# Attention and feed-forward on eight cores: units of 4 heads x 32 rows, 1/rms inside the rotation, plain float32 scores, a reordered head and an output in two halves

## Chip, cores and metric

One Trainium2 chip, all 8 cores, each running the same program on its own rows with no exchange between cores. The metric is the device time of one execution in microseconds (us), that of the slowest core. Engines: PE is TensorE (matrix products), DVE is VectorE, ACT is ScalarE, POOL is GpSimd, and SP is the engine whose queue issues the transfers (DMAs).

## The reference, cut to what matters

```python
# x: (4, 512, 256); 32 query heads, 4 key/value heads, head size 128
xn = layernorm(x)                                  # over the 256 features
q = rope(rms_norm(xn @ Wq) * q_norm_w)             # rms over the 128 of a head
k = rope(rms_norm(xn @ Wk) * k_norm_w);  v = xn @ Wv
scores = q @ k.T / sqrt(128), causal mask
out = softmax(scores) @ v;  attention = out @ Wo
gate, up = qdot(xn, w_gating[0]), qdot(xn, w_gating[1])     # operands rounded to e4m3
ffn = qdot(gelu(gate) * up, w_linear)
result = x + attention + ffn
```

## The kernel before

Two cores share one batch of 512 tokens. A core computes keys and values of all 512 and the queries of 256 rows: of each of the 4 key blocks of 128 tokens its own 64 rows, laid first in the block, so that the score tile of query block i (0 to 3) covers (i+1) x 128 keys.

The 32 heads give 16 units n, one per pair of heads, with 4 score tiles each of 2 heads x 64 rows = 128 partitions by 512, 384, 256 and 128 keys. Queries are projected in 16 pieces u of 4 heads x 128 rows (`q_proj`, L407). The projection and the scores are "three pass" products (L342): both operands are split in a rounded high part and a low remainder in the type float32r, and high x high, high x low and low x high are summed. The high parts are written by ACT (`wq_high` L934, `q_high` L996, `kt_high` L974), the low ones by POOL (`wq_low` L1169) and DVE (`q_low` L733, `kt_low` L707). Score tile 0 (128 keys) is a plain float32 product.

A piece u goes: `q_proj` (PE), `q_squares` (ACT, L983), `q_rotate` (DVE, L711: three multiplications with the rope tables, one of 512 and two of 256 columns) and `q_mean_square` (DVE, L724), then `q_add` (POOL, L1211), `q_transposes` (PE), `q_high`, `q_low`. The rotation works on the unscaled query. 1/rms is made by `q_power` (POOL, L1202) and brought to the partitions of the score tiles by four small transfers per piece (`spread_scales`, L285), which `masked_min` (L748) takes as a scale. In `spread_scales` SP waits for `q_power` and then issues; the loads of Wq, Wo and of the feed-forward weights stand behind it in the same queue.

A unit n goes: `scores` (L434), `masked_min` (DVE: scale, mask, minimum), `softmax_exp` (ACT, L1011), `inverse` (DVE, L766), `normalise` (POOL, L1217; on DVE for the last unit), `transposes` (PE, L461), `pT_copy` (ACT), `weighted_values` (PE, L487), `oT_copy` (ACT), `out_proj` (PE, L503) into `bank_y`. The feed-forward weights are rounded beside this in 12 pieces (`wf_exponent` and `wf_magic` on DVE, `wf_add` on POOL L1224, `wf_round` on DVE), one per stage; the feed-forward products (`ffn_gate`) stand in stages 9 to 14, with `gate_argument` on POOL (L1228).

The order of every engine is written out by hand: a head of single calls, then stages t (`body(t)` and `late_body(t)`), in each of which an engine works on units t+1, t and t-1. On PE (L597):

```python
scores(t + 1, 3); transposes(t, 0); scores(t + 1, 2); scores(t + 1, 0)
transposes(t, 1); q_transposes(t + 3); weighted_values(t - 1)
scores(t + 1, 1); transposes(t, 2); q_proj(t + 5)
part(middle.get(t)); out_proj(t - 1); part(end.get(t))
```

In `q_proj`, `q_rope` (the end of `q_rotate`) frees the one bank that the projections share. In the head, `x_copy(1)` on DVE (L842), on which half of the first key projection waits, stands behind `norm_weights` and `mask_copy`, which wait for the rope tables. The output is added and written in one piece at the end (L821 to L831, L336).

## Time and profile before

| what | value |
|---|---|
| time, median of 2 runs | 202.26 us (201.47 to 203.04) |
| profiled execution, its own time | 199.94 us |
| span of its slowest core (core 5) | 198.0 us (others 193.8 to 197.4) |
| mean granted TensorE clock of the cores | 0.965 to 0.982 |
| busy on core 5: PE, PE weight load | 172.6 us (87%), 139.5 us (70%) |
| busy on core 5: DVE, ACT, POOL | 138.3 us, 128.4 us, 134.0 us (65% to 70%) |
| chain that ended last, by engine | PE 49%, POOL 10%, ACT 6%, DVE 6%, issue 4%, DMA 3% |
| bytes moved | 14.54 MB, 73 GB/s on the mean |

The span runs from the first to the last instruction of the slowest core; 1.94 us of the execution's own time lie outside it. Busy times are sums of instructions, so engines overlap. The granted clock is the share of full TensorE speed.

### The profile page before, as it was taken

The numbers are of one execution on the slowest core, as the hardware profiler recorded it, in microseconds if no ns is written. First come the engines' busy times: TensorE is split into PE (matmuls) and PEld (weight loads), VectorE is DVE, ScalarE is ACT, GpSimd is POOL, SyncE is SP. The second block draws the span as 40 slices with busy tenths as digits, with TensorE's granted clock in tenths as the row PEclk, the third lists the DMA queues.
The fourth block names the chain that finished last, engine by engine and source line by source line (L and its number), as shares of the span: only waits on it lengthen the run. The fifth ranks groups of instructions, "written<-read, shape, count | busy, mean of one in ns | idle before, by whom it ended". The sixth has DMA issues, their size and how long they took to land.

```text
span 198.0 us, 3539 instructions; the slowest of 8 cores (193.8 to 198.0 us)
## 1 busy us (share of the span) xinstructions
PE 172.6 (87%) x965; PEld 139.5 (70%) x965; DVE 138.3 (70%) x371; ACT 128.4 (65%) x459; POOL 134.0 (68%) x149
## 2 busy tenths in 40 slices
PE   7723999779689499999999899999999979799993
PEld 2422899579568378878887778878888758478762
DVE  2546432454778499888699999887676998976412
ACT  2233374399958496977798487967788667468520
POOL 0339588069897798987979998787488866550300
PEclk9985699999999999999999999999999999999999
DMA  5993891400004500415051401511040005100001
GB/s 124 231 296 118 228 208 45 96 14 4 0 2 85 128 2 3 127 34 162 0 159 12 151 12 46 123 37 56 7 154 0 0 5 152 60 0 3 0 0 53
DMA packets 10882, 14.54 MB, mean 73 GB/s; under 512 B 5744, under 2 KB 6640, under 8 KB 10864
## 3 DMA queue, kind: packets, MB, share of 16 engines
q1 hardware_dynamic: 10864, 14.33, 27.2%
q8 instruction: 8, 0.13, 0.3%
q14 instruction: 10, 0.08, 0.2%
HBM read 14.02 MB, written 0.26 MB: 72 GB/s over the span
## 4 chain that ended last, share of the span: by engine, by line
PE 49%; POOL 10%; ACT 6%; DVE 6%; issue 4%; DMA 3%; SPq 1%; DVEq 0%; ACTq 0%; POOLq 0%
PE bank_o L500 14%; PE bank_y L514 9%; PE bank_t L484 6%; DMA wq_raw<-in_wq 3%; PE bank_m L431 3%; PE bank_s L345 2%; PE bank_s L344 2%; PE bank_s L343 2%; POOL probs L1222 2%; ACT probs L1016 2%; PE bank_q L345 2%; PE bank_q L343 2%; PE bank_q L344 2%; POOL wf_raw L1226 2%; ACT q_square L993 2%
## 5 line engine op out<-in xcount | busy, mean ns | idle before, releaser
L762 DVE CUSTOM_DVE_ANT_0 probs<-bank_s,maskf,q_scale 128x512 f32<-128x512 f32 (+2 forms) x64 | 33.2, 547 | 16.9 <-PE bank_s L345 9.3
L1016 ACT ACTIVATE probs<-probs,exp_bias 128x512 f32<-128x512 f32 (+2 forms) x64 | 35.9, 563 | 13.2 <-DVE exp_bias L762 13.1
L1222 POOL TENSOR_SCALAR probs<-probs,inv_sum 128x512 f32<-128x512 f32 (+3 forms) x60 | 35.6, 601 | 8.0 <-DVE inv_sum L771 8.0
L500 PE MATMUL bank_o<-pT,v_sb 128*128 128x512 f32 (+3 forms) x128 | 37.2, 434 | 0.0
L1028 ACT ACTIVATE pT<-bank_t 128x512 f32<-128x512 f32 (+1 forms) x48 | 25.5, 532 | 17.1 <-PE bank_t L484 17.1
L500 PEld LDWEIGHTS bank_o<-pT,v_sb 128*128 128x128 f32 x128 | 23.1, 190 | 12.8 <-issue 7.6
L514 PE MATMUL bank_y<-wo_sb,oT 128*128 128x256 f32 x128 | 30.6, 382 | 1.2 <-ACT oT L1040 1.2
L484 PE MATMUL bank_t<-given,probs 128*128 128x128 f32 x160 | 25.8, 273 | 3.0 <-POOL probs L1222 2.9
L1215 POOL TENSOR_TENSOR rope_a<-rope_a,rope_b 128x512 f32<-128x512 f32 x16 | 20.7, 1291 | 10.7 <-DVE rope_b L674 10.6
L514 PEld LDWEIGHTS bank_y<-wo_sb,oT 128*128 128x128 f32 x128 | 23.4, 190 | 5.0 <-issue 1.9
L1171 POOL TENSOR_TENSOR wq_lo<-wq_raw,wq_hi 128x512 fp32r<-128x512 f32 x16 | 20.8, 1306 | 7.6 <-ACT wq_hi L940 7.6
L484 PEld LDWEIGHTS bank_t<-given,probs 128*128 128x128 f32 x160 | 19.5, 140 | 6.2 <-POOL probs L1222 2.6
L343 PE MATMUL bank_s<-kt_hi,q_hi 128*128 128x512 f32 (+2 forms) x48 | 20.9, 436 | 2.6 <-DVE exp_bias L762 2.6
L1226 POOL TENSOR_TENSOR wf_raw<-wf_raw,wf_pow 128x512 f32<-128x512 f32 x12 | 18.8, 1565 | 6.4 <-DVE wf_pow L788 6.4
L993 ACT ACTIVATE q_square<-bank_q 128x128 bf16<-128x128 f32 x56 | 14.6, 279 | 4.5 <-PE bank_q L345 4.5
L343 PE MATMUL bank_q<-wq_hi,xq_hi 128*128 128x512 f32 x28 | 12.7, 453 | 5.0 <-issue 3.3
L1209 POOL TENSOR_TENSOR q_rstd<-q_meansq,neg_half 128x4 f32<-128x4 f32 x16 | 16.6, 1039 | 0.0
L345 PE MATMUL bank_s<-kt_hi,q_lo 128*128 128x512 f32 (+2 forms) x48 | 16.3, 341 | 0.0
L344 PE MATMUL bank_s<-kt_lo,q_hi 128*128 128x512 f32 (+2 forms) x48 | 16.2, 338 | 0.0
L1040 ACT ACTIVATE oT<-bank_o 128x256 f32<-128x256 f32 x32 | 10.5, 383 | 7.1 <-PE bank_o L500 7.1
L940 ACT ACTIVATE wq_hi<-wq_raw 128x512 fp32r<-128x512 f32 x16 | 10.0, 624 | 5.8 <-DMA wq_raw<-in_wq 5.8
L741 DVE TENSOR_TENSOR q_lo<-bank_m,q_hi 128x256 fp32r<-128x256 f32 x24 | 9.3, 415 | 5.5 <-ACT q_hi L1008 5.5
(119 smaller groups left out, 368.3 us busy)
## 6 DMA issues: line engine op xcount, KB each, us to landing
wq_raw<-in_wq SPq DMA_DIRECT2D x8, 512.0 KB, 6.0
wo_sb<-in_wo SPq DMA_DIRECT2D x8, 512.0 KB, 4.5
wf_raw<-in_wf SPq DMA_DIRECT2D x12, 256.0 KB, 4.0
q_scale<-q_rstd SPq DMA_DIRECT2D x64, 0.5 KB, 1.8
x_sb<-in_x SPq DMA_DIRECT2D x2, 256.0 KB, 3.8
wv_sb<-in_wv SPq DMA_DIRECT2D x1, 512.0 KB, 10.1
given<-in_tables SPq DMA_DIRECT2D x1, 384.0 KB, 9.2
wk_sb<-in_wk SPq DMA_DIRECT2D x1, 384.0 KB, 8.9
```

The source lines that it names most:

```text
L343: pe.matmul(bank_ap, a_hi, b_hi, start=first, stop=False)
L344: pe.matmul(bank_ap, a_hi, b_lo, start=False, stop=False)
L345: return pe.matmul(bank_ap, a_lo, b_hi, start=False, stop=last)
L484: mm = pe.transpose(bank[:, to:to + P], probs[:, n % 2, first:first + P], idf)
L500: mm = pe.matmul(bank_o[:, j * P:NB * P], v_sb[:, j, g], p_keys(r, j), start=(j == 0), stop=(j == NB - 1))
L514: mm = pe.matmul(bank_y[:, c * C:(c + 1) * C], oT[:, n % 2, h, c * P:(c + 1) * P], wo_sb[:, k % 2, (2 * n + h) % WOC], start=(n == 0 and h ...
L762: dve.tensor_tensor_reduce(probs[:, r, tri(i)], bank_s[i % 2][:, part_of_bank(i)], maskf[:, S - w:S], scale=q_scale[:, q % 3, i // 2, s:s ...
L1016: act.activation(p, p, ACT.Exp, bias=exp_bias[:, n % 2, i:i + 1], scale=-1.0, accum_out=row_sum[:, n % 2, i:i + 1]).then_inc(exp_done[i], 1)
L1028: act.activation(p_blocks(n % 2, kind), src, ACT.Copy).then_inc(pT_done[kind], 1)
L1171: pool.tensor_tensor(wq_lo[:, q % 2, c], wq_raw[:, q % 2, c], wq_hi[:, q % 2, c].bitcast(F32), ALU.subtract).then_inc(wq_lo_done, 1)
L1222: pool.tensor_scalar(p, p, inv_sum[:, n % 2, i:i + 1], 1.0, ALU.mult, ALU.mult).then_inc(probs_ready[i], 1)
L1226: pool.tensor_tensor(wf_raw[:, i % WFR], wf_raw[:, i % WFR], wf_pow[:, i % 2], ALU.add).then_inc(wf_sum, 1)
```

## The change

Query rows are now 8 groups of 32 instead of 4 of 64. A unit n is 4 heads x 32 rows per key block, one piece u feeds one unit, and even units skip the last 64 keys of each tile (`width`), whose part of `probs` is zeroed once. Scores are one plain float32 product each, so `q_high`, `q_low`, `kt_high` and `kt_low` become single copies (`q_copy`, `kt_copy`); so is the first pair of query projections. `q_rotate` takes 1/rms as a scalar in 8 multiplications of 128 columns (2 per head), and `spread_scales` and the scale of `masked_min` are gone; the same holds for the keys (`k_rotate`), where `k_scale` goes. `q_mean_square` is a reduction over two columns, one of which holds the epsilon. The rope tables are made on DVE instead of POOL, the first `q_add` too. The head is reordered on all engines, and two transfers of it are issued from ACT. Output projections come one stage later; the last `out_proj`, the sum and the write are done by halves of the rows. Cut to its core:

```diff
+    LATE, LAST = 13, NP - 1
...
+        def width(n, i):
+            return (i + 1) * P - (G2 if n % 2 == 0 else 0)
...
+                if q == 2:
+                    sp.wait_ge(q_ready, RT)
+                elif q > 2:
+                    sp.wait_ge(wq_lo_done, CC * (q - 2))
                 sp.dma_start(wq_raw[:, q % 2], wq[:, q]).then_inc(wq_in[q % 2], 16)
...
-            def spread_scales(u):
...
-                for h in range(2):
-                    for a in range(2):
-                        sp.dma_start(q_scale[h * R0:(h + 1) * R0, q % 3, c, 2 * a:2 * a + 2],
-                                     q_rstd[a * R0:(a + 1) * R0, k, 2 * h:2 * h + 2]).then_inc(q_scaled[k], 16)
...
+            sp.dma_start(x_sb[:, 0:2], x[:, 0:2]).then_inc(x_in[0], 16)
             sp.dma_start(given[:, 0:D], tables[:, 0:D]).then_inc(ident_in, 16)
-            sp.dma_start(wk_sb[:, 0], wk[:, 0]).then_inc(wk_in[0], 16)
+            sp.dma_start(given[:, D:7 * D], tables[:, D:7 * D]).then_inc(tables_in[0], 16)
             load_wq(0)
-            sp.dma_start(given[:, D:7 * D], tables[:, D:7 * D]).then_inc(tables_in[0], 16)
...
+            sp.dma_start(given[:, 7 * D:9 * D + G2], tables[:, 7 * D:9 * D + G2]).then_inc(tables_in[1], 16)
...
             load_wf(0)
+            load_wq(2)
             load_wf(1)
-            load_wq(2)
+            load_wo(0)
             load_wf(2)
+            load_wq(3)
             load_wf(3)
-            load_wo(0)
             load_wo(1)
...
-            spread_scales(0)
-            spread_scales(1)
-            load_wq(3)
-            spread_scales(2)
-            spread_scales(3)
-            spread_scales(4)
-            load_wq(4)
...
+            for t in range(NP):
...
+            for c in range(RT):
+                sp.wait_ge(ffn_added, 1 + c)
+                sp.wait_ge(y_added, 1 + c)
+                sp.dma_start(out_rows[:, c], y_sb[:, c]).then_inc(y_out, 16)
+            sp.wait_ge(y_out, 32)
...
+                if q == 0:
+                    pe.wait_ge(wq_in[0], 16)
+                    pe.wait_ge(xq_done, 2)
+                    for k in range(CC):
+                        mm = pe.matmul(q_bank(u)[:], xq[:, k, c * P:(c + 1) * P], wq_raw[:, 0, k], start=(k == 0), stop=(k == CC - 1))
+                    mm.then_inc(q_ready, 1)
...
-                if i == 0:
-                    mm = pe.matmul(bank[:, part_of_bank(0)], q0[:, q % 2, 2 * pair:2 * pair + 2].rearrange("p h r -> p (h r)"), kt0[:, g],
-                                   start=True, stop=True)
-                else:
-                    a_hi, a_lo = (t[:, q % 2, i, 2 * pair:2 * pair + 2].rearrange("p h r -> p (h r)") for t in (q_hi, q_lo))
-                    mm = three_pass(bank[:, 0:w], a_hi, a_lo, kt_hi[:, g, 0:w], kt_lo[:, g, 0:w], True, True)
+                mm = pe.matmul(bank, qT[:, n % 2, i].rearrange("p h r -> p (h r)"), kt[:, g, 0:w], start=True, stop=True)
...
+                elif n == NP - 1:
+                    pe.wait_ge(y_added, 1)
...
             q_proj(0)
             q_proj(1)
             v_proj(0)
+            k_transposes(0)
+            v_proj(1)
+            q_transposes(0)
             k_proj(1)
-            k_transposes(0)
-            q_transposes(0)
-            v_proj(1)
-            q_transposes(1)
-            v_proj(2)
             scores(0, 3)
             scores(0, 2)
             scores(0, 0)
+            v_proj(2)
+            q_transposes(1)
             q_proj(2)
-            q_proj(3)
             scores(0, 1)
             k_proj(2)
             scores(1, 3)
-            v_proj(3)
-            k_proj(3)
-            q_transposes(2)
-            transposes(0, 0)
             scores(1, 2)
             scores(1, 0)
+            q_proj(3)
+            k_transposes(1)
+            v_proj(3)
+            scores(1, 1)
+            transposes(0, 0)
+            q_transposes(2)
+            k_proj(3)
             transposes(0, 1)
+            transposes(0, 2)
             q_proj(4)
-            scores(1, 1)
-            q_transposes(3)
-            transposes(0, 2)
-            q_proj(5)
             def body(t):
                 scores(t + 1, 3)
                 scores(t + 1, 2)
                 scores(t + 1, 0)
                 transposes(t, 1)
-                q_transposes(t + 3)
                 weighted_values(t - 1)
+                q_transposes(t + 2)
                 scores(t + 1, 1)
                 transposes(t, 2)
-                q_proj(t + 5)
+                out_proj(t - 2)
                 part(middle.get(t))
-                out_proj(t - 1)
+                q_proj(t + 4)
                 part(end.get(t))
...
+            n = NP - 1
+            weighted_values(n - 1)
+            transposes(n, 0)
+            transposes(n, 1)
+            out_proj(n - 2)
+            transposes(n, 2)
+            ffn_down(0)
+            ffn_down(1)
+            weighted_values(n)
+            out_proj(n - 1)
+            out_proj(n)
...
-                dve.wait_ge(q_sq, u + 1)
+                    dve.wait_ge(q_tables_made, 1)
+                dve.wait_ge(q_pow, u + 1)
...
-                rotate(rope_a[:, u % 2], rope_b[:, u % 2], heads_of(q_bank(u)[:]), cq[:, u % RT], sq[:, u % RT]).then_inc(q_rope, 1)
+                for h in range(HU):
+                    at = slice(h * D, (h + 1) * D)
+                    src, rstd = q_bank(u)[:, at], q_rstd[:, u % 2, h:h + 1]
+                    dve.scalar_tensor_tensor(rope_a[:, u % 2, at], src, rstd, cq[:, u % RT], ALU.mult, ALU.mult)
+                    op = dve.scalar_tensor_tensor(halves(rope_b[:, u % 2, at]), swapped(src), rstd, halves(sq[:, u % RT]),
+                                                  ALU.mult, ALU.mult)
+                op.then_inc(q_rope, 1)
...
+            def first_q_add():
+                dve.wait_ge(q_rope, 1)
+                dve.tensor_tensor(rope_a[:, 0], rope_a[:, 0], rope_b[:, 0], ALU.add).then_inc(q_added, 1)
...
-                dve.tensor_scalar(q_meansq[:, u % 2], q_sumsq[:, u % 2], RMS_EPS * D, None, ALU.add).then_inc(q_ms, 1)
-            def q_low(u):
...
-                    op = dve.tensor_tensor(q_lo[:, u // RT % 2, i], src[:, i - first], q_hi[:, u // RT % 2, i].bitcast(F32), ALU.subtract)
-                op.then_inc(q_lo_done, 1)
+                dve.tensor_reduce(q_meansq[:, u % 2], q_sumsq[:, u % 2], AXIS.X, ALU.add).then_inc(q_ms, 1)
...
                     dve.wait_ge(pT_ready[(1, 2, 1, 0)[i]], n - 1)
-                s = 2 * (i % 2) + n % 2
-                dve.tensor_tensor_reduce(probs[:, r, tri(i)], bank_s[i % 2][:, part_of_bank(i)], maskf[:, S - w:S],
-                                         scale=q_scale[:, q % 3, i // 2, s:s + 1], scalar=NO_MIN, op0=ALU.add, op1=ALU.min,
-                                         accum_out=exp_bias[:, r, i:i + 1]).then_inc(min_done[i], 1)
-            def inverse(n, tiles):
+                dve.tensor_tensor_reduce(probs[:, r, cols(n, i)], bank_s[i % 2][:, part_of_bank(n, i)], maskf[:, S - w:S],
+                                         scale=1.0, scalar=NO_MIN, op0=ALU.add, op1=ALU.min,
+                                         accum_out=exp_bias[:, r, column(i)]).then_inc(min_done[i], 1)
...
-            norm_weights()
-            mask_copy()
             x_copy(1)
-            xq_low(0)
-            xq_low(1)
+            key_tables()
+            dve.wait_ge(eps_made, 2)
+            k_mean_square(0)
+            query_tables()
             k_rotate(0)
-            k_mean_square(0)
+            q_mean_square(0)
             first_k_add()
             q_rotate(0)
+            first_q_add()
+            q_mean_square(1)
+            mask_copy()
             q_rotate(1)
-            q_mean_square(0)
-            q_mean_square(1)
-            q_low(0)
-            kt_low(0)
-            q_low(1)
+            k_mean_square(1)
+            xq_low()
             masked_min(0, 3)
             masked_min(0, 2)
             masked_min(0, 0)
...
             def body(t):
+                q_mean_square(t + 3)
                 masked_min(t + 1, 3)
+                q_rotate(t + 3)
                 masked_min(t + 1, 2)
-                q_rotate(t + 4)
-                q_low(t + 3)
-                inverse(t + 1, slice(2, 4))
-                masked_min(t + 1, 1)
                 masked_min(t + 1, 0)
                 if t in wf_at:
                     wf_exponent(wf_at[t])
+                inverse(t + 1, 0)
+                masked_min(t + 1, 1)
+                if t in wf_at:
                     wf_magic(wf_at[t])
                 if t - 1 in wf_at:
                     wf_round(wf_at[t - 1])
-                q_mean_square(t + 4)
-                inverse(t + 1, slice(0, 2))
+                inverse(t + 1, 1)
...
                     k_mean_square(keys_at[t])
-                for g in parts_at("T", t):
-                    kt_low(g)
                 if t - 1 in keys_at:
-                    k_scale(keys_at[t - 1])
+                    k_rotate(keys_at[t - 1])
...
-            add_ffn()
-            add_attention()
+            add_attention(0)
+            add_ffn(0)
+            add_ffn(1)
+            dve.wait_ge(ffn_added, 2)
+            add_attention(1)
...
+                if u >= 2:
+                    for i in range(NB):
+                        act.wait_ge(scores_ready[i], u - 1)
+                src = bank_m[:].rearrange("p (h i r) -> p i h r", h=HU, r=G)
+                act.activation(qT[:, u % 2], src, ACT.Copy).then_inc(q_copied, 1)
...
             def body(t):
-                q_add(t + 4)
+                q_add(t + 3)
+                normalise(t + 1, 3)
                 normalise(t + 1, 2)
-                normalise(t + 1, 3)
+                normalise(t + 1, 0)
                 if t in wf_at:
                     wf_add(wf_at[t])
+                normalise(t + 1, 1)
                 for k in parts_at("G", t - 1):
                     gate_argument(k)
-                normalise(t + 1, 0)
-                q_power(t + 4)
-                if (t + 7) // 2 < NQ:
-                    wq_low((t + 7) // 2, (t + 7) % 2)
-                normalise(t + 1, 1)
                 if t in keys_at:
                     k_power(keys_at[t])
-                    k_add(keys_at[t])
+                q_power(t + 4)
+                if (t + 6) // 2 < NQ:
+                    wq_low((t + 6) // 2, (t + 6) % 2)
+                if t - 1 in keys_at:
+                    k_add(keys_at[t - 1])
```

## Rows read from the trace of the kernel before

**Rows 1.** The page, part 1: busy time, share and instructions of each engine

```profile
PE 172.6 (87%) x965; PEld 139.5 (70%) x965; DVE 138.3 (70%) x371; ACT 128.4 (65%) x459; POOL 134.0 (68%) x149
```

**Rows 2.** Windows: stretch and length, busy time per engine, PEclk, DMA share, GB/s

```profile
10.00:23.80 13.80, 6.78 (x20) 5.54 (x21) 7.13 (x13) 4.58 (x20) 9.55 (x11) 0.63 0.71 207
37.00:50.30 13.30, 11.19 (x86) 10.57 (x86) 7.68 (x28) 11.74 (x46) 8.97 (x10) 1.00 0.18 42
50.30:70.00 19.70, 14.23 (x80) 11.54 (x79) 13.78 (x42) 13.89 (x65) 16.57 (x19) 1.00 0.27 54
70.00:150.00 80.00, 79.22 (x438) 65.11 (x438) 68.61 (x181) 62.06 (x232) 68.67 (x74) 1.00 0.24 67
150.00:190.00 40.00, 36.32 (x203) 28.44 (x202) 31.20 (x80) 25.87 (x72) 20.29 (x25) 1.00 0.10 27
```

**Rows 3.** Chain that ended last, one stage: start, length, engine, output, line

```profile
121.25 0.24 PE bank_s L345
...
122.66 0.44 PE bank_t L484 x4
...
123.54 2.16 PE bank_o L500 x8
...
129.85 0.23 PE bank_s L345
```

**Rows 4.** Timeline of the head: start, length, instruction, idle time before and releaser

```profile
11.40 0.63 ACT L940 ACTIVATE wq_hi<-wq_raw 128x512 fp32r<-128x512 f32 x1 [2.25 <-DMA wq_raw<-in_wq]
...
12.31 0.50 DVE L667 TENSOR_SCALAR norm_w<-given 128x128 f32<-128x128 f32 x3 [4.00 <-DMA given<-in_tables]
...
19.10 0.77 PE L343 MATMUL bank_q<-wq_hi,xq_hi 128*128 128x512 f32 x1 [3.33 <-issue]
...
37.19 0.75 DVE L762 CUSTOM_DVE_ANT_0 probs<-bank_s,maskf,q_scale 128x512 f32<-128x512 f32 x1 [5.06 <-DMA q_scale<-q_rstd]
...
38.52 1.95 PE L377 MATMUL bank_t<-wk_sb,xT 128*128 128x128 f32 x16
...
53.61 0.39 PE L343 MATMUL bank_s<-kt_hi,q_hi 128*128 128x512 f32 x1
```

**Rows 5.** Chain that ended last, between 60 and 68 us

```profile
60.57 6.61 DMA wq_raw<-in_wq
```

**Rows 6.** Timeline of DVE in one stage

```profile
123.25 0.69 DVE L671 TENSOR_TENSOR rope_a<-bank_q,cq 128x512 f32<-128x512 f32 x1
123.85 0.75 DVE L674 TENSOR_TENSOR rope_b<-bank_q,sq 128x256 f32<-128x256 f32 x2
124.51 0.75 DVE L741 TENSOR_TENSOR q_lo<-bank_m,q_hi 128x256 fp32r<-128x256 f32 x2
...
126.50 0.35 DVE L762 CUSTOM_DVE_ANT_0 probs<-bank_s,maskf,q_scale 128x128 f32<-128x128 f32 x1
...
126.77 0.70 DVE L783 TENSOR_SCALAR wf_pow<-wf_raw 128x512 uint32<-128x512 uint32 x1
...
128.45 1.24 DVE L731 TENSOR_SCALAR q_meansq<-q_sumsq 128x4 f32<-128x4 f32 x1
```

**Rows 7.** Timeline of POOL in the same stage

```profile
124.68 1.28 POOL L1215 TENSOR_TENSOR rope_a<-rope_a,rope_b 128x512 f32<-128x512 f32 x1 [0.39 <-DVE rope_b L674]
125.94 1.25 POOL L1222 TENSOR_SCALAR probs<-probs,inv_sum 128x384 f32<-128x384 f32 x2
128.02 1.65 POOL L1226 TENSOR_TENSOR wf_raw<-wf_raw,wf_pow 128x512 f32<-128x512 f32 x1 [0.83 <-DVE wf_pow L788]
129.86 0.37 POOL L1222 TENSOR_SCALAR probs<-probs,inv_sum 128x128 f32<-128x128 f32 x1 [0.19 <-DVE inv_sum L771]
130.19 1.02 POOL L1209 TENSOR_TENSOR q_rstd<-q_meansq,neg_half 128x4 f32<-128x4 f32 x1
```

**Rows 8.** Timeline of the tail, last output projection

```profile
192.71 1.97 PE L514 MATMUL bank_y<-wo_sb,oT 128*128 128x256 f32 x8 [0.40 <-ACT oT L1040]
```

**Rows 9.** Chain that ended last, its last piece

```profile
194.72 0.69 DVE y_sb L831
```

577 lines of the change are left out of this document (256 added, 321 removed).

## Prediction

> **What bounds the kernel now.** I read the busy times first. PE is busy for 172.6 us, 87% of the span, and no other engine for more than 70% [rows 1]: PE sets the pace unless a chain of waits crosses it. Windows show where it does. From 70 to 150 us PE is busy for 79.22 of 80 us at full clock: nothing is to be had there but PE's own work. The loss lies elsewhere: 7.0 of 13.8 us idle in 10:23.8, with the granted clock down to 0.63; 2.1 us in 37:50.3; 5.5 us in 50.3:70; 3.7 us in 150:190 [rows 2].
>
> The chain that ended last gives a stage of the middle: from one pass of the 512-key tile to the same pass of the next unit, 121.25 to 129.85, are 8.60 us [rows 3]. In it, a three-pass instruction of 512 columns takes 0.233 us (0.455 ns a column), four block transposes 0.44 us (0.11 each), and the 8 instructions of `weighted_values` 2.16 us. Those are two instructions for each of 4 products of 512, 384, 256 and 128 columns, 2560 columns in all: 0.844 ns a column and instruction, so 1.69 ns for a column of a plain float32 product. A stage adds up to scores 1152 x 3 x 0.455 ns + 0.22 = 1.79, ten transposes 1.10, four for the queries 0.44, values 2.16, `q_proj` 6 x 0.233 = 1.40, `out_proj` 8 x 256 x 0.844 ns = 1.73: 8.62 us, which is the 8.60 seen.
>
> The rest explains the losses. In the head Wq lands by 11.40 and the tables by 12.31; DVE waits 4.00 us for the tables with `x_copy(1)` behind, and the first `q_proj` starts at 19.10; the first `masked_min` waits 5.06 us for its scale and starts at 37.19; stage 1 begins at 53.61 [rows 4]. At 60.57 a Wq load that stood in SP's queue behind `spread_scales` takes 6.61 us of the chain [rows 5].
>
> **The change on PE.** Scores of an even unit have 448+320+192+64 = 1024 columns, 1.73 us; of an odd one 1280, 2.16 us. The mean of 1.94 is 0.15 more than 1.79: plain float32 is no gain on PE, the cut width only pays for it, +2.4 us over 16 units. The bounds are +2.4 and +5 us, if the narrow tiles pay the weight load. I take the lower, as the products of 128 columns in `bank_o` follow the same rate. The first two `q_proj` cost 2 x 4 x 0.43 = 3.46 instead of 2.80. A stage is then 8.77 us.
>
> **The head.** `x_copy(1)` no longer waits for the tables, so the first key projection ends at about 11 us. The tables now go ahead of Wq: they take its landing (11.4) and Wq theirs (12.3). `q_proj(0)` waits for nothing else, as it needs no high and low parts, and starts at 12.3 instead of 19.10. From there PE's list to stage 1 holds two plain projections (3.46), seven key or value projections of 1.95 [rows 4] (13.7), three `q_proj` (4.2), eight score tiles (3.9) and 30 block transposes (3.3): 28.6 us. Waits in it, laid out by hand with the durations of [rows 6, 7]: 0.4 for the first `q_add` (tables on DVE to 12.4, k 1/rms to 13.7, k rotation to 15.9, q 1/rms to 17.1, rotation to 19.4, add to 20.0) and 0.8 for `k_transposes(1)`. Stage 1 starts at 12.3+28.6+1.2 = 42.1 us. Before it was 53.61, with one `q_proj` (1.4) more done: 10.1 us of real gain. It holds the whole removal of `spread_scales`, the rounding of Wq off the path, and the slow clock: before, PE was idle for 7.0 us of 10:23.8 and granted 0.63 on the mean, between its two levels of 1.2 and 2.4 GHz; now it rests for 1.3 us only, and I take the full clock.
>
> **DVE and POOL.** `q_rotate` was one operation of 512 and two of 256 columns, 123.25 to 124.51 = 1.3 us [rows 6]. Eight new ones of 128 columns with a scalar per partition, from PSUM, are not in the trace. The nearest is the 128-column `masked_min`, also from PSUM and with such a scalar: next start 0.27 us later, though its own length is 0.35. Bounds: 8 x 0.20 = 1.6 (the 256-column pitch of 0.33 less 128 columns) and 8 x 0.415 = 3.3 (one L674 in full). I take 8 x 0.27 = 2.2 us. `q_low` (0.6) and the scalars of four `masked_min` (0.3) go, and `q_mean_square`, four numbers that take 1.24 us beside a POOL operation [rows 6], becomes a reduction of some 0.2. DVE's sum per stage falls slightly, so as an engine it doesn't bind.
>
> The order does. The rotation now waits for `q_power`, which stands last on POOL behind the previous unit's `normalise`, and these wait on DVE behind the previous rotation. Counted from the end of a rotation: `masked_min` 2 and 0 (0.6); `wf_exponent`, held up by `q_add` until 1.3 as `q_mean_square` is above, to 1.7; `inverse` to 1.9; three `normalise` (1.25 for two [rows 7], with 0.37, and 0.4 lost to `wf_magic`) to 4.0; `wf_add` 1.65 to 5.65; `normalise` to 6.05; `q_power` 1.02 to 7.1; rotation 2.2: 9.3 us. This closed loop is 0.5 us longer than PE's 8.77. I take it as the stage.
>
> The Trainium skill speaks against such small operations ("VectorE: DVE Perf Modes", section on the TRN2 errata): each pays a fixed cost, so tiles should have 512 elements or more, and its formula (N+151)/0.96 gives 290 ns for 128. By it the rotation is 2.3 instead of 2.2 us, and the sum 1.1 us more. The 512-column operation here takes 0.69 us, which agrees.
>
> **The sum.** Stage 1 has no `out_proj`. In it POOL ends the `q_add` before at 44.3, `q_power` follows to 45.3 and the rotation ends at 47.6. Eleven more rotations at 9.3 give 149.9; `k_power` comes into the loop twice (1.0 each), `k_rotate` on DVE twice (0.5 each), `gate_argument` twice (a multiply and an add of POOL, 1.9 each): +6.8, so the last rotation ends at 156.7. That is in stage 12. PE takes over when tile 0 of unit 13 is normalised, 4.0 later: 160.7. To the end of stage 13: 0.44+2.16+0.44+0.33+0.22+1.73 = 5.3, 166.0; stage 14: 7.2, 173.2; tail: values twice 4.32, transposes 1.1, `out_proj` three times 5.2, `ffn_down` 16 x 0.11 = 1.8: 12.4, 185.6, and 0.5 because the last `out_proj` waits for DVE to read the other half of its bank: 186.1. Before, `oT_copy` stood alone (0.40 idle [rows 8]) and the sum of 0.69 at 194.72 was followed by 2.6 us to the end of the span [rows 9]; by halves the sum is 0.4 and the write 2.5. The span is 189.0 us against 198.0, the profiled execution 190.9 against 199.94. The two runs of before have a median 1.2% above their profiled one; the same factor gives 193.2, and I say 193.
>
> **The rivals.**
> PE stays the bound: `wf_exponent` slips in before `q_add`, and the loop closes in 8.8. For it: POOL had 0.39+0.83+0.19 us of gaps in the stage [rows 7]. Against: the rotation had none of these waits before. Nine stages x 0.5 and part of the gate stages fall away, some 5 us: 188.
> The head is slow: the clock falls in 12.3 to 23 after all (0.63 in 10:23.8 [rows 2]), and 5 us of the list run at half rate: 198. Against: the pause is 1.3 us, where 7.0 us of that window were idle.
> The change doesn't do what it says for SP's queue: the Wq loads are freed of `spread_scales`, but now wait for `wq_lo_done` of the round before last, and a landing of 6.6 us [rows 5] is met again in stage 2 or 3: 3 us, 196.
> The other side: the rotation is priced by length, 8 x 0.415 = 3.3 us. The loop is then 10.4, 1.1 more in 11 stages, 12 us: 205. It loses against before from 3.1 us a rotation on. Against: back-to-back DVE operations of 512 columns start 0.60 apart, not 0.69 [rows 6].
>
> **How the numbers follow.** Forecast 193 (190 to 196): 0.52. PE bound 188: 0.20. Slow head 198: 0.13. SP's queue 196: 0.06. Dear rotation 205: 0.09. The range 186 to 200.5 takes in all but the last and the tails, and also the +2.6 us of scores at the upper bound. About 2% is what a measurement of this kernel can tell: faster means under 198.2. Forecast, PE bound and SP's queue give 0.50+0.20+0.04, the slow head half of its share: 0.80. Above 206.3 lies less than half of the dear rotation: 0.04. The rest is 0.16.
>
> **What would show it.** Right: `q_proj(0)` at 12 to 13 us, stage 1 at 41 to 44, rotations of 2.1 to 2.4 us, stages of 9.2 to 9.4 in the middle with POOL and DVE in the chain and PE idle 0.5 a stage, no wait on Wq, scores of 1.7 and 2.2 us. Wrong: stages of 8.8 (PE the bound) or over 10; a clock under 1.0 after 13 us; a rotation that waits long for `q_power` in stages without `wf_add`.

## The result, and the profile after

| | before | after |
|---|---|---|
| time, median | 201.48 us (42 runs) | 203.32 us (43 runs) |
| ratio to before | | 1.0114 (95% interval 1.0092 to 1.0136) |
| profiled execution, span | 199.94, 198.0 us | 201.56, 199.8 us |

The numbers of before are those of the longer comparison. The forecast was 193 us, faster; the change makes no difference of 2%, and is 1.1% slower. Since one die runs slower in part of the executions and a ratio leaves those out, e7, e9, e10, e11 and e12 below have no ratio that I use (e7, e11 and e12 have one undisturbed time each, 196.04, 194.05 and 194.03 us), and for them I compare cores within the profiles.

The page of after, slowest core (core 2): busy times, PE's granted clock in tenths over 40 slices of the span, and the chain that ended last.

```profile
PE 177.6 (89%) x913; PEld 131.4 (66%) x913; DVE 135.2 (68%) x440; ACT 121.9 (61%) x418; POOL 124.5 (62%) x142
...
PEclk9969999999999999999999999999999997999999
...
DVE 34%; POOL 27%; PE 19%; issue 11%; ACT 5%; DMA 3%; DVEq 0%; ACTq 0%; POOLq 0%
```

DVE and POOL, 16% of the chain before, are now 61% of it: PE waits for them. Where, the windows of the late part show first (columns as in [rows 2]):

```profile
160.90:183.70 22.80, 17.31 (x82) 12.02 (x80) 17.88 (x46) 13.37 (x37) 12.32 (x14) 0.93 0.08 24
183.70:199.80 16.10, 12.78 (x66) 9.67 (x66) 4.73 (x14) 3.75 (x8) 0.00 (x0) 1.00 0.06 18
```

PE is idle for 5.5 of 22.8 us behind the last rotation, where the whole of 150:190 lost 3.7 [rows 2], and its granted clock is 0.93 there: it fell to 1.2 GHz in the head (the digit 6 of PEclk) and once more here (the digit 7). The head, timeline of core 2 and then of core 1:

```profile
5.89 0.75 DVE L641 BATCH_NORM_STATS2 bn<-x_sb 128x6 f32<-128x256 f32 x2 [4.25 <-DMA x_sb<-in_x]
...
9.06 0.63 PE L352 MATMUL bank_o<-given,x_sb 128*128 128x128 f32 x4 [2.15 <-DVE x_sb L654]
...
10.47 3.63 PE L377 MATMUL bank_t<-wk_sb,xT 128*128 128x128 f32 x16
...
13.89 1.52 PE L414 MATMUL bank_q<-wq_raw,xq 128*128 128x512 f32 x3
...
45.42 0.91 PE L451 MATMUL bank_s<-kt,qT 128*128 128x448 f32 x2
```

```profile
4.15 0.75 DVE L641 BATCH_NORM_STATS2 bn<-x_sb 128x6 f32<-128x256 f32 x2 [2.51 <-DMA x_sb<-in_x]
...
8.73 2.11 PE L377 MATMUL bank_t<-wk_sb,xT 128*128 128x128 f32 x16
...
10.67 1.88 PE L414 MATMUL bank_q<-wq_raw,xq 128*128 128x512 f32 x4
...
42.14 0.91 PE L451 MATMUL bank_s<-kt,qT 128*128 128x448 f32 x2
```

Same program, same execution: on core 1 the first half of x is there at 4.15 us and stage 1 starts at 42.14 (forecast 42.1); on core 2 x comes 1.74 us later, PE pauses for 2.15 us, the first key projection takes 3.63 instead of 2.11, and stage 1 starts 3.28 us later. Stage 1 began at 53.61 before [rows 4], so the gain of the head is there, 8.2 us between the slowest cores; core 1 is 11.5 us ahead of the old slowest core.

A stage of the middle on core 1, DVE and POOL, from one rotation's end to the next rotation:

```profile
76.60 0.34 DVE L726 SCALAR_TENSOR_TENSOR rope_b<-bank_q,q_rstd,sq 128x128 f32<-128x128 f32 x1
...
77.54 1.04 DVE L782 TENSOR_SCALAR wf_pow<-wf_raw 128x512 uint32<-128x512 uint32 x1
78.67 0.18 DVE L770 RECIPROCAL inv_sum<-row_sum 128x3 f32<-128x3 f32 x1
...
78.95 2.29 POOL L1188 TENSOR_SCALAR probs<-probs,inv_sum 128x512 f32<-128x512 f32 x3 [0.65 <-DVE inv_sum L770]
...
81.21 1.26 POOL L1192 TENSOR_TENSOR wf_raw<-wf_raw,wf_pow 128x512 f32<-128x512 f32 x1
...
82.46 0.47 POOL L1188 TENSOR_SCALAR probs<-probs,inv_sum 128x256 f32<-128x256 f32 x1
82.90 1.01 POOL L1175 TENSOR_TENSOR q_rstd<-q_meansq,neg_half 128x4 f32<-128x4 f32 x1
...
83.95 0.35 DVE L725 SCALAR_TENSOR_TENSOR rope_a<-bank_q,q_rstd,cq 128x128 f32<-128x128 f32 x1 [1.25 <-POOL q_rstd L1175]
```

That is the closed loop of the forecast: to inverse 1.7, to normalise 0.3, three of them 2.26, `wf_add` 1.25, the fourth 0.44, `q_power` 1.05, and with the rotation of 2.15 some 9.2 us, against 8.60 before [rows 3]. Between the starts of `q_power` on core 1 lie 9.0 and 9.2 us in stages 3 and 4, 9.8 and 10.6 in 5 and 6 (keys), 9.0, 9.2 and 9.5 in 7 to 9, 11.6 and 11.9 in 10 and 11 (`gate_argument`).

### The profile page after: what moved, and what is told of

The parts are those of the page before. It is cut to its first block, busy times and chain, and to the rows that moved or that the text cites. A ratio compares the mean times of both kernels' runs of the same rounds, so it can differ in the third digit from the quotient of the medians.

```text
span 199.8 us, 3362 instructions; the slowest of 8 cores (196.8 to 199.8 us)
## 1 busy us (share of the span) xinstructions
PE 177.6 (89%) x913; PEld 131.4 (66%) x913; DVE 135.2 (68%) x440; ACT 121.9 (61%) x418; POOL 124.5 (62%) x142
## 4 chain that ended last, share of the span: by engine, by line
DVE 34%; POOL 27%; PE 19%; issue 11%; ACT 5%; DMA 3%; DVEq 0%; ACTq 0%; POOLq 0%
POOL probs L1188 10%; POOL q_rstd L1175 7%; DVE rope_b L726 6%; DVE rope_a L725 6%; DVE wf_pow L782 5%; DVE probs L758 4%; PE bank_o L495 4%; POOL wf_raw L1192 4%; PE bank_s L451 3%; PE bank_y L510 3%; PE bank_t L377 3%; DMA x_sb<-in_x 3%; ACT probs L999 2%; DVE k_b L703 2%; PE bank_t L478 2%
## 5 line engine op out<-in xcount | busy, mean ns | idle before, releaser
L999 ACT ACTIVATE probs<-probs,exp_bias 128x448 f32<-128x448 f32 (+3 forms) x64 | 34.0, 532 | 35.8 <-DVE exp_bias L758 35.8
L1188 POOL TENSOR_SCALAR probs<-probs,inv_sum 128x448 f32<-128x448 f32 (+7 forms) x60 | 39.3, 667 | 16.4 <-DVE inv_sum L770 16.4
L451 PE MATMUL bank_s<-kt,qT 128*128 128x320 f32 (+7 forms) x128 | 40.6, 422 | 4.4 <-DVE exp_bias L758 4.4
L725 DVE SCALAR_TENSOR_TENSOR rope_a<-bank_q,q_rstd,cq 128x128 f32<-128x128 f32 x56 | 19.3, 345 | 15.9 <-POOL q_rstd L1175 15.9
L758 DVE CUSTOM_DVE_ANT_0 probs<-bank_s,maskf 128x448 f32<-128x448 f32 (+3 forms) x64 | 27.5, 451 | 3.4 <-PE bank_s L451 3.1
L451 PEld LDWEIGHTS bank_s<-kt,qT 128*128 128x128 f32 x128 | 21.2, 192 | 12.2 <-issue 8.4
L726 DVE SCALAR_TENSOR_TENSOR rope_b<-bank_q,q_rstd,sq 128x128 f32<-128x128 f32 x56 | 19.2, 343 | 0.0
L992 ACT ACTIVATE qT<-bank_m 128x512 f32<-128x512 f32 x16 | 9.5, 596 | 10.6 <-PE bank_m L434 10.6
L782 DVE TENSOR_SCALAR wf_pow<-wf_raw 128x512 uint32<-128x512 uint32 x12 | 13.6, 1136 | 0.0
L999 ACT ACTIVATION_READ_ACCUMULATOR probs<-probs,exp_bias 128x1 f32 x64 | 12.1, 189 | 0.0
```

The lines of the kernel that those rows point to most:

```text
L451: mm = pe.matmul(bank, qT[:, n % 2, i].rearrange("p h r -> p (h r)"), kt[:, g, 0:w], start=True, stop=True)
L725: dve.scalar_tensor_tensor(rope_a[:, u % 2, at], src, rstd, cq[:, u % RT], ALU.mult, ALU.mult)
L726: op = dve.scalar_tensor_tensor(halves(rope_b[:, u % 2, at]), swapped(src), rstd, halves(sq[:, u % RT]), ALU.mult, ALU.mult)
L758: dve.tensor_tensor_reduce(probs[:, r, cols(n, i)], bank_s[i % 2][:, part_of_bank(n, i)], maskf[:, S - w:S], scale=1.0, scalar=NO_MIN, op0 ...
L999: act.activation(p, p, ACT.Exp, bias=exp_bias[:, n % 2, column(i)], scale=-1.0, accum_out=row_sum[:, n % 2, column(i)]).then_inc(exp_done[ ...
L1188: pool.tensor_scalar(p, p, inv_sum[:, n % 2, column(i)], 1.0, ALU.mult, ALU.mult).then_inc(probs_ready[i], 1)
```

## The experiments

One early core of each profile (x there by 4.5 us), read off its timeline, in us. The time between the last rotation and the end of PE depends on TensorE's granted clock too. So the next two columns give it for all cores of the profile, with the number of cores: those on which the clock held (1.00 on the mean of this stretch) and those on which it fell to 1.2 GHz in it (a mean of 0.95, or 0.91 where the time is 37.5 or more).

| version | last rotation ends | PE ends | between | between, clock held | between, clock fell | ratio to before (95%) |
|---|---|---|---|---|---|---|
| after (core 1) | 157.64 | 194.16 | 36.5 | 35.9 (1) | 36.2 to 36.5 (6), 37.5 (1) | 1.0114 |
| e1 (core 2) | 158.29 | 194.83 | 36.5 | | 36.3 to 36.5 (4), 37.5 to 37.7 (4) | 1.0122 (1.0071 to 1.0173) |
| e2 (core 3) | 152.96 | 189.32 | 36.4 | 35.9 to 36.0 (3) | 36.3 to 36.5 (5) | 0.9778 (0.9693 to 0.9864) |
| e3 (core 1) | 151.84 | 187.84 | 36.0 | 36.0 (5) | 36.6 to 36.7 (2), 37.9 (1) | 0.9686 (0.9604 to 0.9767) |
| e4 (core 3) | 157.90 | 193.77 | 35.9 | 35.9 (8) | | 1.0020 (0.9976 to 1.0065) |
| e5 (core 2) | 158.06 | 194.29 | 36.2 | | 36.2 to 36.6 (7), 37.7 (1) | 0.9956 (0.9906 to 1.0005) |
| e6 (core 3) | 158.85 | 199.06 | 40.2 | | 39.1 to 40.3 (8, mean 0.96) | 1.0271 (1.0205 to 1.0337) |
| e7 (core 4) | 153.94 | 189.28 | 35.3 | 35.0 to 35.4 (5), 36.0 (1), 36.9 (1) | 36.7 (1) | |
| e9 (core 3) | 157.12 | 191.63 | 34.5 | 33.2 (3) | 34.5 to 34.9 (5) | |
| e10 (core 1) | 158.38 | 194.92 | 36.5 | | 36.2 to 36.6 (6), 37.5 to 37.7 (2) | |
| e11 (core 1) | 152.84 | 188.77 | 35.9 | 35.9 (cores 0, 1, 4 and 5) | | |
| e12 (core 3) | 153.34 | 186.65 | 33.3 | 33.3 (8) | | |
| e13 (core 1) | 158.30 | 194.16 | 35.9 | 34.3 (1) | 35.5 to 35.9 (7) | 1.0073 (1.0021 to 1.0126) |
| e14 (core 3) | 158.53 | 193.80 | 35.3 | 34.2 to 34.3 (4) | 34.2 (1), 35.3 (3) | 0.9988 (0.9937 to 1.0039) |
| e15 (core 0) | 153.26 | 186.56 | 33.3 | 33.3 (8) | | 0.9550 (0.9482 to 0.9617) |

All start from the kernel after the change, but e8. A ratio says by how much two kernels differ where the slowest core decides; a row of this table, what an edit does on a core with x in time.

**x (e1, e5, e8).** e1:

```diff
             sp.dma_start(x_sb[:, 0:2], x[:, 0:2]).then_inc(x_in[0], 16)
+            sp.dma_start(x_sb[:, 2:NB], x[:, 2:NB]).then_inc(x_in[1], 16)
...
-            act.dma_start(x_sb[:, 2:NB], x[:, 2:NB]).then_inc(x_in[1], 16)
```

> The second half of x is issued on SP right behind the first, ahead of the identity, as before the change; ACT's queue keeps only the first quarter of wk. Theory (the late landing of x moved the whole head): the first bn_stats starts at about 4.2 us instead of 5.89, x_transposes at 7.4 instead of 9.06, PE's pause after the warm-up is 0.6 us instead of 2.15, so the granted clock does not fall and the first key projection takes about 2 us instead of 3.6. Then q_proj(0) starts at about 12.3 (when Wq has landed), stage 1 at 43 to 44 instead of 45.4, and the time falls by 1.5 to 3 us: about 0.997 to 1.004 of before, where the changed kernel has 1.011. Rival (transfers share the same DMA engines, and Wq and the tables set the start anyway): x lands no earlier or q_proj(0) starts at 13.9 as now, time within 0.5 us of the changed kernel.

The rival held: no gain. On core 1 of e1 it is even later:

```profile
7.04 0.75 DVE L642 BATCH_NORM_STATS2 bn<-x_sb 128x6 f32<-128x256 f32 x2 [5.40 <-DMA x_sb<-in_x]
```

Over its cores this start runs from 3.81 to 7.04 us. Which half goes first isn't it; a transfer of ACT's (wk) was left. e5 takes that away as well:

```diff
             sp.dma_start(given[:, 0:D], tables[:, 0:D]).then_inc(ident_in, 16)
+            sp.dma_start(wk_sb[:, 0], wk[:, 0]).then_inc(wk_in[0], 16)
...
-            act.dma_start(wk_sb[:, 0], wk[:, 0]).then_inc(wk_in[0], 16)
```

> Both halves of x, the identity and the first quarter of wk are issued from SP, in that order, then the rope tables and Wq; ACT issues no transfer any more. In the five profiles of versions with an ACT transfer so far, the first bn_stats starts anywhere from 3.81 to 7.04 us, another time on each core, and the slowest core is always one of the late ones; in the profile of the kernel before, all eight cores start it at 3.90 to 4.76. Theory (a second queue issuing at the same moment as the first is what makes x late): all eight cores start bn_stats before 4.9 us, the spans of the cores lie within 2 us of each other, and the time falls by 1.5 to 3 us: 0.997 to 1.004 of before. Rival (the size and order of what follows x in the queue, 384 KB of tables at once, delays it on some cores): starts still spread to 6 us or more and the time stays within 0.7 us of the changed kernel.

The latest of its eight cores, core 4:

```profile
4.58 0.75 DVE L643 BATCH_NORM_STATS2 bn<-x_sb 128x6 f32<-128x256 f32 x2 [2.94 <-DMA x_sb<-in_x]
```

All start at 3.73 to 4.58, the spans are 196.4 to 198.6 us, and the ratio goes from 1.0114 to 0.9956: 1.6%, 3.2 us. e8 is the counterproof, in the kernel before:

```diff
-            sp.dma_start(wk_sb[:, 0], wk[:, 0]).then_inc(wk_in[0], 16)
...
+            act.dma_start(wk_sb[:, 0], wk[:, 0]).then_inc(wk_in[0], 16)
```

> The kernel before, with the first quarter of wk issued from ACT at the start instead of from SP as its fourth transfer. Theory (second queue makes x late): the first bn_stats, which in the kernel before starts at 3.90 to 4.76 us, now starts at over 5 us on two or more of the eight cores. Its time moves less than that of the changed kernel would, because its head waits for Wq, tables and the scales at 37 us anyway: 0 to +1 us. Rival (the order behind x): bn_stats stays under 4.9 us on all cores and the time is unchanged.

Six of eight cores now start at over 5 us (core 7 below), and the ratio is 0.9977 (0.9930 to 1.0024): there the late x costs nothing, as its head waits for tables and scales in any case [rows 4]. Its first query projection starts at 18.3 to 19.5 us, where the kernel before has 17.4 to 19.4. The change took that slack away and brought the late x in.

```profile
6.80 0.75 DVE L635 BATCH_NORM_STATS2 bn<-x_sb 128x6 f32<-128x256 f32 x2 [5.27 <-DMA x_sb<-in_x]
```

A late x is not the only way to a slow head. On four cores of e7, e11 and e12, which issue everything from SP, x is there in time (3.57 to 4.28 us) but Wq isn't: PE waits 1.9 to 3.2 us for it, the clock falls, and stage 1 starts at 45.2 to 47.6 us. Core 4 of e12, where the other seven are at 42.0 to 42.4:

```profile
13.02 3.35 PE L416 MATMUL bank_q<-wq_raw,xq 128*128 128x512 f32 x4 [2.17 <-DMA wq_raw<-in_wq]
```

**The closed loop (e2, e3, e10).** e2, on POOL:

```diff
                 normalise(t + 1, 0)
-                if t in wf_at:
-                    wf_add(wf_at[t])
                 normalise(t + 1, 1)
...
                 q_power(t + 4)
+                if t in wf_at:
+                    wf_add(wf_at[t])
```

> On POOL wf_add moves from ahead of the last normalise of a stage to behind q_power; nothing else. Theory (the closed loop rotation, normalise, wf_add, normalise, q_power, rotation sets the stage at 9.16 us): q_power comes 1.3 us earlier, the loop is then about 7.9 us and shorter than PE's list, so PE sets the stage: 8.75 to 8.85 us from one q_power to the next in the middle stages, DVE's wait for q_power under 3 us in all instead of 18, the last rotations 3 to 4.5 us earlier and the time about 3 to 4 us less (0.990 to 0.997 of before), unless the feed-forward stages eat it. Rival (the stage is set by PE and by the price of its plain float32 products, and the waits of DVE are slack): stages stay at 9.1 to 9.2 and the time within 0.5 us of the changed kernel.

The last rotation ends 4.7 us earlier on a core with x at the same time, and PE is 48% of the chain again. On core 1:

```profile
80.51 0.16 DVE L741 TENSOR_REDUCE q_meansq<-q_sumsq 128x4 f32<-128x8 f32 x1 [1.36 <-ACT q_square L980]
...
80.75 1.02 POOL L1175 TENSOR_TENSOR q_rstd<-q_meansq,neg_half 128x4 f32<-128x4 f32 x1 [0.51 <-DVE q_meansq L741]
```

`q_power` waits for `q_mean_square`, that for ACT and so for PE's projection: PE paces. Stages 3 and 7 take 8.6 us, and 4, 5 and 8 take 9.2 to 9.3, with a key part in them, so stages 3 and 7 gained only 0.3, 4 and 8 nothing, and stage 9 lost 0.7; the gain came from stages 1, 2, 5, 6, 10 and 11 (0.9, 1.0, 0.5, 0.7, 1.2 and 0.6). The mechanism was as expected, the sizes were not: stages of 8.75 to 8.85 everywhere were wrong, the last rotation came 4.7 us earlier instead of 3 to 4.5, and the ratio fell to 0.9778, where 0.990 was the lowest expected.

e3 takes the wait itself away; the queries' 1/rms is left out of the result:

```diff
-                dve.wait_ge(q_pow, u + 1)
...
-                    src, rstd = q_bank(u)[:, at], q_rstd[:, u % 2, h:h + 1]
+                    src, rstd = q_bank(u)[:, at], neg_half[:, h:h + 1]
```

> The rotation of the queries multiplies by a constant instead of 1/rms and no longer waits for q_power; q_power itself is still computed. The 1/rms of the queries is left out of the result. Theory (closed loop): this cuts the loop wholly, stages fall to PE's 8.77 us, some 0.4 x 9 us in the plain stages and some of the 0.9 to 2 us more in the gate and key stages; 4 to 7 us off (0.977 to 0.992 of before). If it gives clearly more than the move of wf_add behind q_power, the difference is what the wait still costs in the key and gate stages. Rival (something else on DVE or POOL is late in its place, q_add or the normalise): stages over 9.0 us, less than 2 us off.

The last rotation ends 5.8 us earlier, 1.1 more than in e2 (0.35 of it already in the head): at least four fifths of what the wait costs came through `wf_add`. The ratio of 0.9686 is below the 0.977 to 0.992 expected. e10 tests the other term that I had put into the loop:

```diff
                 masked_min(t + 1, 3)
+                if t in wf_at:
+                    wf_exponent(wf_at[t])
                 q_rotate(t + 3)
                 masked_min(t + 1, 2)
                 masked_min(t + 1, 0)
-                if t in wf_at:
-                    wf_exponent(wf_at[t])
```

> On DVE wf_exponent moves from ahead of inverse to ahead of q_rotate, into the wait for q_power; wf_add stays where it is in the changed kernel. Theory (closed loop, each term of which counts): wf_exponent's 1.1 us fall out of the stretch from the rotation to inverse, the wait of DVE for q_power shrinks by the same, but ACT's three softmax_exp of the same stretch then end last, so the loop closes 0.3 to 0.6 us earlier: 8.8 to 8.9 us where it is 9.16, the last rotation 3 to 4 us earlier, the kernel 2.5 to 4 us less (0.992 to 0.999 of before). Rival (only POOL's operations set the loop): nothing, 9.16 stays.

The rival held: nothing gained. In the same stage of e10 on core 1,

```profile
76.85 0.34 DVE L726 SCALAR_TENSOR_TENSOR rope_b<-bank_q,q_rstd,sq 128x128 f32<-128x128 f32 x1
...
78.92 0.18 DVE L770 RECIPROCAL inv_sum<-row_sum 128x3 f32<-128x3 f32 x1 [1.05 <-ACT probs L999]
```

`inverse` starts 2.07 us behind the last part of the rotation with `wf_exponent` gone, as it did with it (76.60 to 78.67): two `softmax_exp` of ACT end there. `wf_exponent` lay beside them and was no term of the loop.

**The late stages (e4, e6, e9, e13, e14).** Stage 12 of after, core 2:

```profile
160.81 0.60 PE L522 MATMUL bank_m<-x,wg 128*128 128x256 fp8e4 x4
...
163.75 0.61 ACT L1048 ACTIVATE gate_t<-gate_b 128x512 f32<-128x512 bf16 x1
...
164.27 0.58 ACT L1034 ACTIVATE up_b<-bank_m 128x512 bf16<-128x512 f32 x1
...
164.90 1.04 PE L522 MATMUL bank_m<-x,wg 128*128 128x256 fp8e4 x4 [3.49 <-ACT up_b L1034]
```

PE has filled `bank_m` by 161.4 and waits for its copy, which stands on ACT behind `softmax_exp(13, 1)` and `gate_square`. e4 moves the copies (`part_copy`), in stages 9 to 11 likewise ahead of `gate_square`:

```diff
+                if t == LATE - 1:
+                    part_copy(middle.get(t))
                 softmax_exp(t + 1, 1)
```

> On ACT the copy of a feed-forward product out of bank_m stands ahead of gate_square in stages 9 to 11, and in stage 12 ahead of the last softmax_exp too; nothing else. Theory (PE's 5.9 us of waits ahead of ffn_gate parts, 3.49 of them in stage 12, are waits for copies queued behind other work of ACT): the wait of 3.49 becomes 1.5 to 2.0, the waits of 1.2 become 0.5, and the start of stage 14 comes 2 to 3 us earlier, with the same gain at the end. Rival (in these stages the chain through DVE's and POOL's act, wf and gate parts is as late): PE's wait moves from ffn_gate to the transposes that follow, and the time changes by less than 0.7 us.

On like cores the rival held: PE ends 0.4 us earlier. In e4 on core 1 the wait is 1.90, but then:

```profile
164.37 0.61 PE L522 MATMUL bank_m<-x,wg 128*128 128x256 fp8e4 x4 [1.90 <-ACT up_b L1034]
...
164.82 0.92 PE L451 MATMUL bank_s<-kt,qT 128*128 128x448 f32 x2
...
167.00 1.24 DVE L806 TENSOR_SCALAR act_magic<-act_b 128x512 uint16<-128x512 uint16 x1
...
169.59 1.26 DVE L817 TENSOR_TENSOR act<-act_b,act_magic 128x512 bf16<-128x512 bf16 x1
170.77 0.61 DVE L758 CUSTOM_DVE_ANT_0 probs<-bank_s,maskf 128x448 f32<-128x448 f32 x1
```

The scores of unit 14 are written by 165.7, and `masked_min` takes them at 170.77, behind the six operations on a feed-forward block. What e4 does gain is the clock: it holds on all eight cores, and 35.9 us is what the one core of the changed kernel has on which it held. That also goes some way to explain why the ratio fell by 0.9%, more than the core of the table shows, as the clock falls for twice as long on core 7 of the changed kernel (37.5 us). e6 moves the six operations, in all stages: `act_first` to behind `masked_min(t + 1, 0)`, `act_second` to behind `inverse(t + 1, 0)`, ahead of `masked_min(t + 1, 1)`; `gate_tanh` of the late stages stands behind the first `softmax_exp`.

```diff
                 masked_min(t + 1, 0)
+                for k in parts_at("U", t - 2):
+                    for part in range(3):
+                        act_first(k, part)
...
                 inverse(t + 1, 0)
+                for k in parts_at("U", t - 2):
+                    for part in range(3):
+                        act_second(k, part)
                 masked_min(t + 1, 1)
```

> On DVE the six operations on a feed-forward block (act_first, act_second), which stand at the end of a stage ahead of the next q_mean_square and masked_min, move into the waits of the same stage: act_first behind the third masked_min, act_second behind the first inverse; on ACT gate_tanh of the late stages stands two softmax_exp earlier for it. Theory (in stages 11 to 14 these operations, 3.9 to 5.3 us beside POOL, hold back masked_min for scores that have long been there): masked_min(14, 3) and masked_min(15, 3) start within 1.5 us of their scores instead of some 5; the time from the last rotation to the end of PE falls from 36.2-36.5 us to 32-34 and the time of the kernel by 2.5 to 5 us (0.987 to 0.999 of before). Rival (the same work of DVE is only late in another place, inverse and normalise, or PE waits for ffn copies instead): less than 1 us.

Both theories missed: PE ends 4.9 us later. The fourth `masked_min` now comes late, with it the last `softmax_exp`, and behind that on ACT the copy for which PE waits (core 1; the first line is for the last section):

```profile
162.80 0.29 DVE L806 TENSOR_SCALAR act_magic<-act_b 128x512 uint16<-128x512 uint16 x1
...
164.24 0.85 DVE L814 TENSOR_TENSOR act_b<-act_b,act_magic 128x512 bf16<-128x512 bf16 x1
165.12 0.69 DVE L817 TENSOR_TENSOR act<-act_b,act_magic 128x512 bf16<-128x512 bf16 x1
165.74 0.41 DVE L758 CUSTOM_DVE_ANT_0 probs<-bank_s,maskf 128x256 f32<-128x256 f32 x1
166.19 0.51 ACT L1001 ACTIVATE probs<-probs,exp_bias 128x256 f32<-128x256 f32 x1 [2.19 <-DVE exp_bias L758]
...
167.85 1.03 PE L522 MATMUL bank_m<-x,wg 128*128 128x256 fp8e4 x4 [3.40 <-ACT up_b L1036]
```

e9 prices them in their old place: `act_b` times up and the rounding are done for 8 of 512 columns only, and the last operation multiplies `act_b` by itself.

```diff
-                    dve.tensor_tensor(act_b[:], act_b[:], up_b[:, k % 3], ALU.mult).then_inc(act_prod, 1)
+                    dve.tensor_tensor(act_b[:, 0:8], act_b[:, 0:8], up_b[:, k % 3, 0:8], ALU.mult).then_inc(act_prod, 1)
```

> The six operations of DVE on a feed-forward block stay in their place, at the end of a stage, but four of them work on 8 of 512 columns and the last multiplies act_b by itself: the product with up and the rounding of the activation are left out of the result for the rest. Theory (these operations, 3.9 to 5.3 us in a row beside POOL, stand ahead of the next q_mean_square and masked_min in stages 11 to 14 and set the late stages): they shrink to 2 to 2.5 us, 1/rms of the last piece comes 1.5 to 2.5 us earlier after that of the piece before (10.9 to 11.7 us), the time from the last rotation to the end of PE falls from 36.2-36.5 to 32-34 us, and the kernel gains 4 to 6 us against the changed one (0.981 to 0.992 of before). Rival (other waits are just as late there: ACT's copies, inverse and normalise): 35.5 us or more, and under 1.5 us in all.

Where the clock holds (cores 0, 2 and 5), the theory is met: 33.2 us, against 35.9 in the changed kernel. Where it falls, 36.5 becomes 34.5 to 34.9. So the operations cost 1.6 to 2.7 us there; `q_power` of the last piece follows in 11.2 instead of 11.9 us. What a fall costs, cores 3 and 0 of this profile show, with the same wait of PE ahead of it:

```profile
161.12 1.04 PE L522 MATMUL bank_m<-x,wg 128*128 128x256 fp8e4 x4 [2.86 <-ACT up_b L1034]
161.95 1.70 PE L451 MATMUL bank_s<-kt,qT 128*128 128x448 f32 x2
...
170.27 1.10 PE L451 MATMUL bank_s<-kt,qT 128*128 128x512 f32 x2
```

```profile
164.40 0.61 PE L522 MATMUL bank_m<-x,wg 128*128 128x256 fp8e4 x4 [2.85 <-ACT up_b L1034]
164.85 0.92 PE L451 MATMUL bank_s<-kt,qT 128*128 128x448 f32 x2
...
172.24 1.10 PE L451 MATMUL bank_s<-kt,qT 128*128 128x512 f32 x2
```

From the first line to the last are 9.15 us on core 3 and 7.84 on core 0: 1.3 us for the clock alone (0.93 and 1.00 granted in 155:180). Why it fell behind 2.86 us of waiting on one core and not behind 2.85 on the other is not known. e13 is e6 with `act_second` behind the fourth `masked_min` instead of ahead of it, and e14 adds the copies of e4:

```diff
                 inverse(t + 1, 0)
                 masked_min(t + 1, 1)
+                for k in parts_at("U", t - 2):
+                    for part in range(3):
+                        act_second(k, part)
```

> The changed kernel with only the order of DVE's feed-forward parts as in e12: act_first behind the third masked_min, act_second behind the fourth, gate_tanh earlier in the late stages. Theory A (DVE's order alone sets the late stages): 33 to 34 us from the last rotation to the end of PE, where the changed kernel has 36.2 to 36.5, and about 3 us less in all. Theory B (e12 needed both, since the copy out of bank_m that PE waits for still stands behind the last softmax_exp and gate_square on ACT, and that softmax_exp now comes no earlier): 35 us or more, at most 1.3 us less in all, PE's wait of 3.5 us ahead of ffn_gate in stage 12 stays.

> The same with the feed-forward copies of ACT ahead of gate_square as in e4; transfers and wf_add as in the changed kernel. e4 alone gained 0.5 us. Theory A: equal to e13 within 0.6 us. Theory B (two waits in parallel, either of which is enough to hold the late stages): 33.3 us from the last rotation to the end of PE as in e12, 3 us below the changed kernel, and e13 only a fraction of that. The rest of e12's gain, 7 us, would then be x and wf_add.

On core 1 e13 looks like theory B: 35.9, though PE waits 2.65 us there and not 3.5, and since its last rotation ends 0.7 us later, PE ends at 194.16 as in the kernel after the change. But this is a core on which the clock fell; on core 7, where it held, the stretch takes 34.3 us, near theory A's 33 to 34. e14 has the same 34.2 to 34.3 where the clock holds, and keeps it, or is back in time, on five cores instead of one; PE ends 0.4 us earlier on the core of the table, 1.2 and 1.4 on two others, not the 3 us that its theory B wanted. (The ratio of e14 stands 1.3% under the changed kernel's, more than these cores show; the slowest core of a run is one with a late x, and how late differs.) So DVE's order alone is worth 1.6 us at full clock, the copies add none to it and only make a fall rarer, and 0.9 us are left to the 33.3 of e12, which adds the orders of x and `wf_add`. The transfers alone leave the stretch where it was (e5), so I put the 0.9 down to `wf_add`, ahead of the fourth `normalise` and `q_power`, though moved alone it gives nothing there either (e2); no run has e14 with `wf_add` moved and nothing else.

**Together (e7, e11, e12, e15).** e7 has the edits of e2, e4, e5 and e6.

> All four at once: transfers from SP alone, wf_add behind q_power, act_first and act_second in the waits of their stage, feed-forward copies of ACT ahead of gate_square. If the causes are separate links of one path, the gains add: 2 + 4.9 + 3 + 0.7 = 10.6 us against the changed kernel, so 192 to 194 us on this chip's scale, 0.955 to 0.965 of before, which is where the prediction of 193 stood. If the path has only one slack to give, it stays at the best single one, about 0.977.

It stayed short of that (196.04 us in its one undisturbed run): on core 4, an early one, the rotations end at 153.94 and PE at 189.28, against 194.16 at first and 189.32 in e2. On such a core the gain is that of `wf_add` alone; e6's order and the copies add nothing. e11 leaves e6's order out:

> Transfers from SP alone, wf_add behind q_power, and feed-forward copies of ACT ahead of gate_square; the operations on feed-forward blocks stay where the change has them. Theory (separate links): against the changed kernel 2 to 3 us for x, 4.9 for the loop, 0.5 for the copies: 7.4 to 8.4 us, 0.970 to 0.975 of before, with every core's rotations ended by 153.5 and PE done by 189.5 to 190.5.

On core 1 PE ends even earlier than expected, 152.84 and 188.77; on core 0, one of those with a late Wq, the rotations end at 156.43 and PE at 192.38, so "every core" did not hold. The copies gain little beyond e2 (188.96 to 189.46 on its four early cores). e12 adds e13's order of DVE to e11, and e15 is e12 again.

> The same as e11 and act_first behind the third masked_min, act_second behind the fourth one instead of ahead of it, with gate_tanh earlier in the late stages. In e6 act_second ahead of the fourth masked_min held it back by 3 us and with it, on ACT, the last softmax_exp and the copy that PE waits for. Theory: behind it, it fills DVE's wait for that softmax_exp, and the late stages lose the 5 us between scores and masked_min: 33 to 34.5 us from the last rotation to the end of PE, 1.5 to 2.5 us better than e11. Rival (wherever they stand, 4 us of DVE are missing in these stages): 35.3 us or more, no better than e11.

The theory held: 33.3 against 35.9 us, on cores whose clock held in both. The profiled run took 194.03 us, no less than e11's 194.05, because its core 4 had the late Wq above: it took 192.2 us and the other seven 189.2 to 189.5, where the cores of e11's run took 191.0 to 192.3. Stage 12 of e12 on core 0:

```profile
155.65 0.61 PE L524 MATMUL bank_m<-x,wg 128*128 128x256 fp8e4 x4 [0.92 <-ACT up_b L1038]
...
156.81 0.99 PE L453 MATMUL bank_s<-kt,qT 128*128 128x448 f32 x2 [0.55 <-DVE exp_bias L760]
...
159.43 0.60 DVE L760 CUSTOM_DVE_ANT_0 probs<-bank_s,maskf 128x448 f32<-128x448 f32 x1
```

PE's wait is 0.92 where it was 3.49, and `masked_min` comes 2.6 us behind the start of its scores, where e4 had 6.0.

> The kernel of e12 on another chip in five rounds, to give its ratio an interval: all cores' rotations ended by 153.5 us and PE by 187, 0.958 to 0.967 of before. If the single undisturbed time of 194.03 us was luck of that chip, it is 0.97 or more.

192.65 us, 4.5% under the kernel before and 5.6% under the changed one (0.955 / 1.0114): the version that beats both. The ratio is just below the expected 0.958 to 0.967; the rotations end by 153.6 and PE by 186.9, but on core 1 (154.2 and 187.5). Its cores, span and granted clock:

```profile
core 0: 189.2 us, clock 1.000
core 1: 190.2 us, clock 1.000
...
core 7: 189.6 us, clock 1.000
```

## Why the prediction was wrong

The forecast's profiled execution was 190.9 us, the real one took 201.56. The 10.7 us are 3.3 in the head, 0.9 in the rotations, 6.3 from the last of them to the end of stage 14 and 0.5 in the tail, less 0.3 behind PE's end and outside the span.

- **What bounds the kernel before; PE's terms.** Right. Plain float32 scores save nothing, and where PE paces (e2) a stage without extra parts takes 8.6 us (forecast 8.77). PE's waits for Wq are gone behind the head, where 0.7 us is the longest left.
- **The head** (42.1). On an early core 42.14, from two errors that cancel: `q_proj(0)` starts at 10.67, not 12.3, and the list takes 31.5, not 29.8 us. The step that failed on the core that sets the time is one that I did not price: two transfers issued from ACT beside SP's first ones. x is late on four of eight cores, and on three of these the clock falls in the pause. This is the "slow head" rival (3.63 instead of 2.11 us for the key projection), from a cause that I had not seen. Shown by e5 and e8; its size is 3.3 us in the profile and 3.2 in the ratio.
- **The rotation** (2.2 us). Right: 8 x 0.26 and the last one's length, 2.15. The rival "dear rotation", whose 205 us is nearest to the time measured, had no part in it.
- **The closed loop** (9.3, and 109.1 us for eleven rotations). The mechanism is right (e2, e3), and the sum too, 109.5 on the slowest core, but not by its terms: plain stages took 9.0 to 9.2, as `wf_exponent` was none (e10), and those with gate parts 11.6 and 11.9 where I had 11.2. In stage 11, DVE's feed-forward operations stand ahead of `q_mean_square`, and without most of their work it takes 11.2 (e9); stage 10 has none of them, and its 0.4 us are open.
- **"PE takes over"** (29.4 us from the last rotation to the end of PE). This step failed, and by the most: 36.2 us on the slowest core, 35.9 to 37.5 on all. I added PE's own instructions at full clock and asked in stages 12 to 14 for no other engine. The largest term that a run shows is DVE's six feed-forward operations ahead of `masked_min`: where the clock held, 35.9 us became 33.2 without most of their work (e9), 34.3 with them moved (e13) and 33.3 with them moved and the other three edits made (e12). Then comes the clock, which fell on seven of eight cores behind PE's wait of 3.49 us for the copy out of `bank_m`: 0.3 to 1.6 us here, 1.3 in e9. A clock under 1.0 after 13 us was among the signs of being wrong that I had named. The copies taken alone moved nothing but that (e4), and `wf_add` ahead of the fourth `normalise` holds the rest, up to 0.9 us, which is argued and not shown. The 3.9 us from 29.4 to 33.3, the larger part, were not taken apart by a run. On core 0 of e12 PE still stands idle for 3.6 us of the stretch, in the main for the copy (0.92), for `masked_min` (0.55 and 1.05), for a `pT_copy` (0.43) and in the tail (0.60, of which I had 0.5). By place the 3.9 lie as 1.5 up to the transposes of tile 0 of unit 13, 1.2 in the rest of stage 13, 0.6 in stage 14 and 0.5 in the tail.
- **Tail by halves.** Nearly right: `out_proj` waits 0.6 us for the other half (0.5 forecast).

The kernel of e15, with 192.65 us, is where the forecast was, but partly by luck: its rotations end at 153.3 where I had 156.7, and what follows takes 33.3 where I had 29.4. 193 was the time of this change with its orders mended, not of the change.

## What to carry over

When a chain of waits replaces PE as the pace, follow it through every stage, also those with other side work, and to the end: a sum of one engine's own instructions is a lower bound there, not a forecast. Ask of each small operation that stands in a hand-written order whether another engine's result needs it now (`wf_add` did not have to be ahead of `q_power`); and where a repair gives nothing, look first whether the granted clock was the same on the cores compared, and test it together with the other waits before calling it harmless. A faster head makes the landing of the first inputs, here x and Wq, the thing to look at, on every core, not on one.

## What the hardware showed

- **A second issuing queue at the start makes x late on some cores.** In 48 records of cores with all transfers from SP (before, e5, e7, e11, e12, e15), the first `bn_stats` starts at 3.46 to 4.92 us. In 88 with one or two of ACT's (after, e1 to e4, e6, e8 to e10, e13, e14), it starts at 3.81 to 7.31, in 46 of them at over 5. The Trainium skill ("DMA: Bandwidth & Descriptors", section on issuing engines not being separate DMA queues) says that issuing from several engines only saves the sequencer's time; these runs agree that nothing was won, and the price was 3.2 us. Why one core is hit and another not was not found.
- **One wait can cost twice, by its length and by the clock behind it.** In stage 12 of the changed kernel PE waits 3.49 us on every core. On seven of eight the granted clock then falls from 2.4 to 1.2 GHz, and the stretch behind the last rotation takes 36.2 to 37.5 us instead of 35.9. In e4, with 1.90 us, it falls on none.
- **The same DVE operation differs fourfold beside POOL.** The 16-bit AND on 512 columns took 1.24 us beside POOL's additions (e4, 167.00) and, in e6 and e12, moved to where POOL waits, 0.29 us. The Trainium skill ("SBUF — State Buffer", section on who interferes with whom) describes a port pair that DVE and GpSimd lock for whole instructions; the rows agree.
